# An audio tower: the output projection one iteration later, slots rearranged, weights prepared inside the attention block

## The chip, the core and the metric

The kernel runs on one core of a Trainium2 chip. A core has TensorE (PE; its weight loads are listed as PEld), VectorE (DVE), ScalarE (ACT), GpSimd (POOL) and SyncE (SP), which here issues most DMAs. Each engine runs its own instructions in order, and they wait for one another by semaphores. The metric is device time in microseconds, the median of several runs.

## The reference

`x` is (32, 128, 375): 32 batches of 128 channels over 375 times. Three parts follow one another.

```python
h = ewma(x) @ W.T + b                      # forward and backward scans, 128 -> 256 channels
h = h + attention(layernorm(h))            # 16 heads of 16 channels, 8 key heads, 375 x 375 scores
h = h + feed_forward(layernorm(h))         # gate and up 256 -> 1024, silu, down 1024 -> 256

def attention(x):
    q, k, v = (bitlinear(x, w, b) for each)         # activations to 8 bits, weights to -1, 0, 1
    p = softmax(q @ k.T / 4)
    return bitlinear(layernorm(p @ v) * g + b, wo, bo)

def weight_quant(w):
    scale = 1 / clip(mean(abs(w)), 1e-5)            # so a weight needs its total first
    return clip(round(w * scale), -1, 1) / scale
```

## The kernel before

The kernel has three blocks. `prepare_weights` loads all seven weights, adds up their absolute values (VectorE and ScalarE, one matmul with ones to add over partitions), and makes them ternary; the large ones, for the feed-forward part, are saved to DRAM in bf16. `attention_stage` does the embedding and the attention of all batches, and `feed_forward_stage` the rest. `resid`, in SBUF, holds h of all batches (three tiles of 125 times each).

`attention_stage` is pipelined over batches. In iteration `it` the engines work on several batches, each at its own stage: `EMBED` on batch it + 3 (scans, embedding, centring, 8-bit integers), `PROJECT` on it + 2 (turning x, queries, keys, values, splitting them into three bf16 parts, saving them to DRAM), `MAXIMA` on it + 1 (the largest score of each row), `SCORES` on it (scores, exps, heads), `OUTPUT` on it - 1 (turning the heads back, layernorm, 8-bit integers, output projection). Iterations -3 to 0 and 29 to 32 are written out, 1 to 28 are a loop over pairs.

An iteration has 12 steps n (a group of four heads and a tile of 125 times each). In a step TensorE does four maximum matmuls (u = 0 to 3, L526) into the two halves of `maxima_ps`, four score matmuls in two pairs (L543, k = 0, 1) and the eight matmuls of heads of the step before (L559). VectorE takes each maximum (L717), and ScalarE the exps of each pair (L592). All else that needs PSUM shares one bank, `work_ps`: it is used in *slots*, two to a step (slot 2n at the step's start, 2n + 1 in its middle), in the order of the list `USES`. Each slot is filled by TensorE and emptied by ScalarE or VectorE, and the next slot waits for that. x0 and x1 turn the tokens' integers; qkv0 to qkv2 project; kT, q0T, q1T turn keys and queries; shift0 and shift1 turn the maxima; back0 to back2 turn the heads back; tok01 and tok2 embed (tiles 0 and 1 together); a0 and a1 turn the integers of the heads; wo01 and wo2 project them.

The work between slots stands in tables `extras` by (step, position) of ScalarE and VectorE, and GpSimd's in a fixed order in its `iteration`. The ones named here: `scan` (forward, backward), `centre_heads`, `square_heads`, `scale_heads` (L813), `square_affine`, `largest_head`, `head_factors` (needs GpSimd's `gain_of_heads`, L961 to L965), `centre_tokens`, `square_tokens`, `largest_token`, `token_factors`; on GpSimd `split_shift`, `split_parts` (L919 to L925), `scale_values`, `add_value_bias` (L890), `add_bias` (L979), `multiply_norm`, `gain_of_norm` (L954, L956), `quantise_heads`, `quantise_tokens`.

Queries and keys go through DRAM: SyncE saves the parts when split (`save_keys`, `save_queries`) and loads them as stacks (`load_stack`) for the next iteration's maxima.

## Time and profile before

| what | value |
|---|---|
| median of 3 runs | 1851.7 us (1842.22 to 1851.89) |
| the profiled execution | 1852.62 us, span 1850.8 us, mean granted clock 0.981 |
| busy PE | 1609.7 us (87%) |
| busy DVE | 1471.8 us (80%) |
| busy ACT | 1358.0 us (73%) |
| busy POOL | 1086.1 us (59%) |
| DMA | 139.57 MB, mean 75 GB/s |

Busy times are shares of the whole span, over three stages with different limits: some 31 us of weights, the attention up to about 1395 us, the feed-forward part behind it. A row of the timeline gives the start, the duration, the engine with its line and operation, what is written and read, the shapes, how many instructions are merged, and in brackets the engine's idle time before and what ended it.

### The profile page before, as it was taken

The numbers are of one execution on the slowest core, as the hardware profiler recorded it, in microseconds if no ns is written. First come the engines' busy times: TensorE is split into PE (matmuls) and PEld (weight loads), VectorE is DVE, ScalarE is ACT, GpSimd is POOL, SyncE is SP. The second block draws the span as 40 slices with busy tenths as digits, with TensorE's granted clock in tenths as the row PEclk, the third lists the DMA queues.
The fourth block names the chain that finished last, engine by engine and source line by source line (L and its number), as shares of the span: only waits on it lengthen the run. The fifth ranks groups of instructions, "written<-read, shape, count | busy, mean of one in ns | idle before, by whom it ended". The sixth has DMA issues, their size and how long they took to land. (4 is left out here: it accounts for less than half of the span.)

```text
span 1850.8 us, 38440 instructions
## 1 busy us (share of the span) xinstructions
PE 1609.7 (87%) x10466; PEld 945.8 (51%) x10466; DVE 1471.8 (80%) x3622; ACT 1358.0 (73%) x2701; POOL 1086.1 (59%) x1742
## 2 busy tenths in 40 slices
PE   0489999999999999999999999999983989898987
PEld 0244455555455554454555445554432666666665
DVE  4378888888888888888888888888733778777875
ACT  3237877878877787877787887787673777777775
POOL 1335656666656656665666665665424676777774
PEclk9999999999999999999999999999895999999999
DMA  3223332333332333333333333233200001011011
GB/s 143 79 81 94 98 101 81 97 95 93 95 102 81 93 99 89 97 96 88 91 99 83 96 103 91 81 97 92 77 2 34 26 25 33 27 31 29 29 32 35
DMA packets 115014, 139.57 MB, mean 75 GB/s; under 512 B 8581, under 2 KB 101349, under 8 KB 114466
## 3 DMA queue, kind: packets, MB, share of 16 engines
q1 hardware_dynamic: 114978, 139.15, 26.8%
q8 instruction: 16, 0.26, 0.1%
q14 instruction: 20, 0.16, 0.0%
HBM read 68.81 MB, written 70.31 MB: 75 GB/s over the span
## 5 line engine op out<-in xcount | busy, mean ns | idle before, releaser
L717 DVE TENSOR_REDUCE maxima<-maxima_ps 125x1 f32<-125x375 f32 x1536 | 793.3, 541 | 113.8 <-PE maxima_ps L526 105.6
L592 ACT ACTIVATE probs<-scores_ps 125x750 f32<-125x750 f32 x768 | 590.0, 791 | 65.6 <-PE scores_ps L543 61.6
L526 PE MATMUL maxima_ps<-k_stack,q_stack 96*125 96x375 bf16 x1536 | 543.1, 360 | 78.3 <-DVE maxima L717 62.9
L526 PEld LDWEIGHTS maxima_ps<-k_stack,q_stack 96*125 96x125 bf16 x1536 | 209.3, 137 | 451.5 <-DVE maxima L717 340.0
L543 PE MATMUL scores_ps<-q_stack,k_stack 99*125 99x375 bf16 x1536 | 378.7, 328 | 2.1 <-ACT probs L592 1.8
L559 PE MATMUL heads_ps<-probs,values 125*32 125x375 f32 x3072 | 325.9, 496 | 0.0
L543 PEld LDWEIGHTS scores_ps<-q_stack,k_stack 99*125 99x125 bf16 x1536 | 211.1, 139 | 33.6 <-ACT probs L592 7.2
L1247 DVE SCALAR_TENSOR_TENSOR f_product<-gate_up_ps,f_gate_up_scale,f_silu 125x512 f32<-125x512 f32 x192 | 138.4, 748 | 83.3 <-ACT f_silu L1189 82.5
L1126 PE MATMUL gate_up_ps<-f_gu,f_x_ints_t 128*125 128x512 bf16 x768 | 184.7, 383 | 0.6 <-ACT f_x_ints_t L1208 0.6
L1317 POOL TENSOR_SCALAR f_product_ints<-f_product,f_product_small 125x1024 f32<-125x1024 f32 x96 | 107.6, 1121 | 81.9 <-DVE f_product_small L1264 81.9
L949 POOL TENSOR_TENSOR attn<-attn,w_vec 125x256 f32<-125x256 f32 x96 | 69.8, 728 | 112.5 <-ACT square_junk L638 112.4
L1189 ACT ACTIVATE f_silu<-gate_up_ps,f_gate_up_scale 125x512 f32<-125x512 f32 x192 | 128.5, 686 | 9.4 <-PE gate_up_ps L1126 3.3
L1126 PEld LDWEIGHTS gate_up_ps<-f_gu,f_x_ints_t 128*125 128x125 bf16 x768 | 102.7, 138 | 49.5 <-issue 3.3
L1196 ACT ACTIVATE f_product_t<-turned_ps 128x1000 bf16<-128x1000 f32 x96 | 95.6, 996 | 38.1 <-PE turned_ps L1137 38.1
L1255 DVE TENSOR_REDUCE f_product_amax<-f_product 125x1 f32<-125x1024 f32 x96 | 116.9, 1217 | 2.2
L1137 PE MATMUL turned_ps<-w_ident,f_product_ints 125*128 125x125 f32 x768 | 102.2, 276 | 15.9 <-POOL f_product_ints L1317 15.7
L620 ACT ACTIVATE channels<-work_ps,w_qk_bias,w_scale 128x375 f32<-128x375 f32 x96 | 63.4, 661 | 67.7 <-PE work_ps L456 67.7
L615 ACT ACTIVATE qkv_tokens<-work_ps,token_scale 125x512 f32<-125x512 f32 x96 | 65.9, 687 | 54.3 <-PE work_ps L476 51.2
L559 PEld LDWEIGHTS heads_ps<-probs,values 125*32 125x32 f32 x3072 | 60.7, 108 | 88.1 <-issue 87.3
L1146 PE MATMUL down_ps<-f_down,f_product_t 128*125 128x256 bf16 x768 | 99.7, 273 | 2.2 <-ACT f_product_t L1196 2.2
L1137 PEld LDWEIGHTS turned_ps<-w_ident,f_product_ints 125*128 125x128 f32 x768 | 83.0, 141 | 31.7 <-POOL f_product_ints L1317 31.6
L925 POOL TENSOR_TENSOR parts<-channels,parts 128x375 bf16<-128x375 f32 x96 | 85.0, 885 | 17.6 <-POOL parts L923 17.4
(132 smaller groups left out, 2687.3 us busy)
## 6 DMA issues: line engine op xcount, KB each, us to landing
q_stack<-q_scratch SPq DMA_DIRECT2D x64, 562.5 KB, 4.7
q_scratch<-parts SPq DMA_DIRECT2D x64, 281.2 KB, 3.2
k_stack<-k_scratch SPq DMA_DIRECT2D x64, 281.2 KB, 5.2
q_scratch<-parts SPq DMA_DIRECT2D x64, 187.5 KB, 3.8
out<-f_result SPq DMA_DIRECT2D x32, 375.0 KB
k_scratch<-parts SPq DMA_DIRECT2D x32, 281.2 KB, 3.3
x_sb<-x SPq DMA_DIRECT2D x32, 187.5 KB, 4.7
k_scratch<-parts SPq DMA_DIRECT2D x32, 187.5 KB, 3.8
```

Of the source, the lines that this page charges most:

```text
L526: nc.tensor.matmul(maxima_ps[0:P, u % 2, 0:T], q_stack[parity][0:ROWS, head, tile_cols(t)], k_stack[parity][0:ROWS, head // 2, :], start=T ...
L543: last = nc.tensor.matmul(scores_ps[0:P, k, g, 0:T], k_stack[parity][:, 2 * q + k, tile_cols(t)], q_stack[parity][:, 4 * q + 2 * k + g, :] ...
L559: last = nc.tensor.matmul(heads_ps[32 * i:32 * (i + 1), 0:T], values[parity][:, t, 2 * q + i // 2, :], probs[:, t, i, :], start=(t == 0), ...
L592: nc.scalar.activation(probs[:, n % TILES, 2 * k:2 * k + 2, :], scores_ps[0:P, k, :, 0:T], ACT.Exp, scale=float(D) ** -0.5).then_inc(probs ...
L717: nc.vector.tensor_reduce(maxima[:, t, head:head + 1], maxima_ps[0:P, u % 2, 0:T], axis=AX.X, op=ALU.max)\
L1126: last = nc.tensor.matmul(gate_up_ps[0:P, c, which, :], x_ints_t[parity][:, half, tile_cols(t)], gu[:, half, c0:c0 + CHUNK], start=(half = ...
L1137: last = nc.tensor.transpose(turned_ps[:, i, P * j:P * (j + 1)], product_ints[:, t, c0:c0 + 128], w.ident[0:P, 0:P])
L1146: last = nc.tensor.matmul(down_ps[0:P, 0:E], product_t[:, j, :], down_w[:, j, :], start=(j == 0), stop=(j == NJ - 1))
L1189: nc.scalar.activation(silu[:, c, :], gate_up_ps[0:P, c, 0, :], ACT.Silu, scale=gate_up_scale[parity][:, 0, t:t + 1]).then_inc(silu_ready, 1)
L1247: nc.vector.scalar_tensor_tensor(out=product[:, t, CHUNK * c:CHUNK * (c + 1)], in0=gate_up_ps[0:P, c, 1, :], scalar=gate_up_scale[parity][ ...
L1255: nc.vector.tensor_reduce(product_amax[:, col], product[:, t, :], axis=AX.X, op=ALU.max, apply_absolute_value=True).then_inc(product_amax_ ...
L1317: ts(product_ints[:, t, :], product[:, t, :], product_small[:, 1, t:t + 1], MAGIC, ALU.mult, ALU.add)\
```

## The change

- A sixth stage `CLOSE` (batch it - 2) takes wo01 and wo2: the output projection of a batch runs one iteration after its a0 and a1, at slots 15 and 20. `out_scale` has two buffers by parity. One more iteration stands at the end, and two more are written out ahead of the loop, which has 13 pairs and not 14.
- The slots have a new order: back0 to back2 in slots 5, 6, 7; embedding in three slots of one tile each (tok0, tok1, tok2 in 8, 11, 13); qkv0 in 2, shift1 in 3, q1T in 16, shift0 in 18, a0 and a1 in 21 and 22.
- The tables of ScalarE and VectorE are rearranged to go with it; on GpSimd `add_bias` goes first, `add_value_bias` to just ahead of `quantise_tokens`.
- `prepare_weights` is gone. Its tensors lie in late tiles of `resid` that are written last. The small weights are loaded first on SyncE, the large ones by ScalarE's queue. The small ones are totalled at the start of iteration -3 and made ternary at its step 2; the large ones are totalled and rounded at the start of iteration -2, made ternary by ScalarE at the start of -1, and saved by DMAs that ScalarE issues. SyncE and VectorE wait for that at iteration 0.

```diff
-SCORES, MAXIMA, PROJECT, EMBED, OUTPUT = 0, 1, 2, 3, -1
+SCORES, MAXIMA, PROJECT, EMBED, OUTPUT, CLOSE = 0, 1, 2, 3, -1, -2
 USES = [
     (0, "x0", PROJECT),
     (1, "x1", PROJECT),
-    (2, "shift1", SCORES),
-    (3, "back0", OUTPUT),
-    (4, "qkv0", PROJECT),
-    (5, "back1", OUTPUT),
-    (6, "qkv1", PROJECT),
-    (7, "qkv2", PROJECT),
-    (8, "back2", OUTPUT),
-    (9, "tok01", EMBED),
+    (2, "qkv0", PROJECT),
+    (3, "shift1", SCORES),
+    (4, "qkv1", PROJECT),
+    (5, "back0", OUTPUT),
+    (6, "back1", OUTPUT),
+    (7, "back2", OUTPUT),
+    (8, "tok0", EMBED),
+    (9, "qkv2", PROJECT),
     (10, "kT", PROJECT),
-    (11, "tok2", EMBED),
+    (11, "tok1", EMBED),
     (12, "q0T", PROJECT),
-    (13, "q1T", PROJECT),
-    (16, "shift0", MAXIMA),
-    (20, "a0", OUTPUT),
-    (21, "a1", OUTPUT),
-    (22, "wo01", OUTPUT),
-    (23, "wo2", OUTPUT),
+    (13, "tok2", EMBED),
+    (15, "wo01", CLOSE),
+    (16, "q1T", PROJECT),
+    (18, "shift0", MAXIMA),
+    (20, "wo2", CLOSE),
+    (21, "a0", OUTPUT),
+    (22, "a1", OUTPUT),
 ]
...
-    for it in range(-EMBED, 1):
+    for it in range(-EMBED, 3):
         iteration(it, it % 2)
-    with engine.Fori(0, (B - EMBED - 1) // 2) as pair:
+    with engine.Fori(0, (B - EMBED - 3) // 2) as pair:
...
         @block.scalar
...
                 elif name in ("a0", "a1"):
+                    if name == "a0" and later:
+                        act.wait_ge(filled["wo2"], b)
...
             def centre_tokens(t, d):
                 if t == 0:
-                    wait_alone(act, emptied["tok2"], d + 1, passed)
                     if not isinstance(d, int) or d > 0:
                         wait_alone(act, filled["x1"], d, passed)
+                wait_alone(act, emptied[f"tok{t}"], d + 1, passed)
...
                 (0, 1): [(copy_heads, QUADS - 1, OUTPUT)],
-                (2, 1): [(centre_heads, 0, OUTPUT), (square_heads, 0, OUTPUT), (centre_heads, 1, OUTPUT)],
-                (3, 1): [(copy_heads, 0, SCORES)],
-                (4, 0): [(square_heads, 1, OUTPUT)],
-                (4, 1): [(centre_heads, 2, OUTPUT), (square_heads, 2, OUTPUT)],
-                (6, 0): [(centre_tokens, 0, EMBED)],
-                (6, 1): [(copy_heads, 1, SCORES)],
-                (7, 0): [(centre_tokens, 1, EMBED), (centre_tokens, 2, EMBED)],
-                (8, 0): [(square_affine, 0, OUTPUT), (square_affine, 1, OUTPUT), (square_affine, 2, OUTPUT)],
-                (8, 1): [(square_tokens, 0, EMBED), (square_tokens, 1, EMBED), (square_tokens, 2, EMBED)],
+                (2, 0): [(centre_heads, 0, OUTPUT)],
+                (2, 1): [(square_heads, 0, OUTPUT)],
+                (3, 0): [(centre_heads, 1, OUTPUT)],
+                (3, 1): [(centre_heads, 2, OUTPUT), (copy_heads, 0, SCORES), (square_heads, 1, OUTPUT), (square_heads, 2, OUTPUT)],
+                (4, 0): [(centre_tokens, 0, EMBED)],
+                (5, 1): [(square_tokens, 0, EMBED), (centre_tokens, 1, EMBED)],
+                (6, 1): [(copy_heads, 1, SCORES), (square_affine, 0, OUTPUT), (square_affine, 1, OUTPUT)],
+                (7, 0): [(centre_tokens, 2, EMBED), (square_tokens, 1, EMBED)],
+                (7, 1): [(square_affine, 2, OUTPUT)],
+                (8, 1): [(square_tokens, 2, EMBED)],
                 (9, 1): [(copy_heads, 2, SCORES)],
...
+                if isinstance(it, int) and it == -PROJECT:
+                    total_halves(WU, 0)
+                    total_halves(WD, 1)
...
+                if isinstance(it, int) and it == -MAXIMA:
+                    make_ternary(WG)
+                    make_ternary(WU)
+                    make_ternary(WD)
+                    act.wait_ge(big_done, 3)
+                    act.dma_start(gu_scratch, gu_b).then_inc(big_saved, 16)
+                    act.dma_start(down_scratch, down_b).then_inc(big_saved, 16)
...
         @block.vector
...
                 (0, 1): [(scan, 0, EMBED)],
-                (1, 3): [(scan, 1, EMBED)],
-                (5, 0): [(scale_heads, 0, OUTPUT)],
-                (5, 3): [(scale_heads, 2, OUTPUT)],
-                (6, 0): [(scale_heads, 1, OUTPUT)],
-                (7, 1): [(largest_head, 0, OUTPUT), (largest_head, 1, OUTPUT)],
-                (7, 3): [(largest_head, 2, OUTPUT), (largest_token, 1, EMBED)],
-                (8, 0): [(largest_token, 0, EMBED)],
-                (8, 3): [(head_factors, 0, OUTPUT)],
-                (10, 0): [(largest_token, 2, EMBED)],
-                (10, 1): [(token_factors, 0, EMBED)],
+                (1, 1): [(scan, 1, EMBED)],
+                (4, 2): [(scale_heads, 0, OUTPUT)],
+                (5, 0): [(scale_heads, 1, OUTPUT)],
+                (5, 3): [(largest_token, 0, EMBED)],
+                (6, 1): [(scale_heads, 2, OUTPUT)],
+                (6, 3): [(largest_head, 0, OUTPUT)],
+                (7, 2): [(largest_head, 1, OUTPUT)],
+                (8, 2): [(largest_head, 2, OUTPUT)],
+                (9, 0): [(head_factors, 0, OUTPUT)],
+                (9, 2): [(largest_token, 1, EMBED)],
+                (10, 1): [(largest_token, 2, EMBED)],
+                (10, 2): [(token_factors, 0, EMBED)],
...
+                if isinstance(it, int) and it == -EMBED:
+                    dve.wait_ge(constants_set, CONSTANTS)
+                    total_small()
+                if isinstance(it, int) and it == -PROJECT:
+                    total_big()
+                    round_big()
+                if isinstance(it, int) and it == 0:
+                    dve.wait_ge(big_saved, 32)
                 for n in range(STEPS):
-                    slot(2 * n, it)
+                    if isinstance(it, int) and it == -EMBED and n == 2:
+                        scale_small()
+                        dve.wait_ge(vectors_loaded, 48)
+                    slot(2 * n, it, parity)
...
         @block.gpsimd
...
+                if live(it, OUTPUT):
+                    add_bias(o)
                 if live(it, SCORES):
                     split_shift(1, s)
                 if live(it, MAXIMA):
                     scale_values(m, 1 - parity)
                     split_parts(2, m)
-                    add_value_bias(m, 1 - parity)
                 if live(it, EMBED):
                     add_scans(d)
                 if live(it, OUTPUT):
-                    add_bias(o)
-                    multiply_norm((0, 1), o)
+                    multiply_norm((0,), o)
+                    multiply_norm((1,), o)
                     gain_of_norm(o)
                     multiply_norm((2,), o)
...
                 if live(it, EMBED):
                     gain_of_tokens(d)
+                if live(it, MAXIMA):
+                    add_value_bias(m, 1 - parity)
+                if live(it, EMBED):
                     quantise_tokens(d)
```

The functions that prepare the weights are the old ones, cut up: `total_small` and `total_big` are the old totals, `scale_small` and `round_big` the old scaling and rounding passes on VectorE, `total_halves` and `make_ternary` ScalarE's.

## Rows read from the trace of the kernel before

**Rows 1.** Windows by step: us, busy PE, PEld, DVE, ACT, POOL. Step 3; all twelve.

```profile
445.23:448.32 3.09, 3.09 (x22) 1.64 (x20) 2.33 (x5) 3.04 (x7) 2.43 (x2) 1.00 0.12 38
...
sum 39.64, PE 37.03 PEld 20.00 DVE 34.93 ACT 31.79 POOL 24.61; mean PE 3.09 PEld 1.67 DVE 2.91 ACT 2.65 POOL 2.05
```

**Rows 2.** Waits of TensorE in that iteration: us in total, times, longest us.

```profile
PE maxima_ps L526 <- DVE maxima L717: 1.7, 3, 1.0
PE work_ps L456 <- POOL shift_parts L910: 0.4, 1, 0.4
PE work_ps L503 <- DVE resid L769: 0.3, 1, 0.3
```

**Rows 3.** Timeline of VectorE in that iteration.

```profile
440.74 0.26 DVE L755 RECIPROCAL sum_inverse<-work_ps 125x16 f32<-125x16 f32 x1 [0.21 <-PE work_ps L456]
...
441.38 1.14 DVE L717 TENSOR_REDUCE maxima<-maxima_ps 125x1 f32<-125x375 f32 x2
442.44 1.02 DVE L734 TENSOR_TENSOR_SCAN backward<-w_decay,x_ends,x_sb 128x375 f32<-128x375 f32 x1
...
453.63 0.94 DVE L813 SCALAR_TENSOR_TENSOR attn<-attn,a_small,w_vec 125x256 f32<-125x256 f32 x1 [0.20 <-POOL a_small L956]
454.50 0.53 DVE L717 TENSOR_REDUCE maxima<-maxima_ps 125x1 f32<-125x375 f32 x1
454.95 0.41 DVE L743 SCALAR_TENSOR_TENSOR resid<-work_ps,w_vec 125x256 f32 x1
...
458.04 2.56 DVE L717 TENSOR_REDUCE maxima<-maxima_ps 125x1 f32<-125x375 f32 x5
460.52 0.73 DVE L776 TENSOR_REDUCE u_amax<-attn 125x1 f32<-125x256 f32 x2
...
466.34 0.16 DVE L787 SCALAR_TENSOR_TENSOR a_small<-a_small 125x3 f32<-125x3 f32 x1 [0.80 <-POOL a_small L965]
...
466.69 1.56 DVE L717 TENSOR_REDUCE maxima<-maxima_ps 125x1 f32<-125x375 f32 x3
```

**Rows 4.** Timeline of GpSimd in that iteration.

```profile
436.43 0.21 POOL L902 TENSOR_SCALAR shift_rest<-maxima 125x24 f32<-125x24 f32 x1 [3.64 <-DVE maxima L717]
...
445.16 1.81 POOL L979 TENSOR_TENSOR resid<-resid,w_vec 125x768 f32 x1
...
452.45 0.20 POOL L954 TENSOR_SCALAR a_small<-a_squares 125x3 f32<-125x3 f32 x1 [0.91 <-ACT square_junk L638]
```

**Rows 5.** Timeline of ScalarE in that iteration.

```profile
451.21 0.51 ACT L633 ACTIVATE attn<-attn,a_sum 125x256 f32<-125x256 f32 x1
```

**Rows 6.** Timelines of SyncE's queue and of TensorE, to the next iteration's first maximum.

```profile
463.28 1.43 SPq L401 DMA_DIRECT2D q_scratch<-parts  x3
...
468.31 0.42 SPq L411 DMA_DIRECT2D k_stack<-k_scratch  x1
...
475.35 0.32 PE L526 MATMUL maxima_ps<-k_stack,q_stack 96*125 96x375 bf16 x1
```

**Rows 7.** DMA issues of the page: KB each, median us to landing.

```profile
k_stack<-k_scratch SPq DMA_DIRECT2D x64, 281.2 KB, 5.2
```

**Rows 8.** Timelines of VectorE and TensorE at the start.

```profile
11.59 2.29 DVE L226 TENSOR_REDUCE sums<-gu_f 128x1 f32<-128x2048 f32 x1 [5.07 <-DMA gu_f<-gu_t]
...
19.11 1.29 DVE L242 TENSOR_SCALAR gu_f<-gu_f,inverse 128x2048 f32<-128x2048 f32 x1
...
26.49 1.01 DVE L248 TENSOR_SCALAR qkv_f<-qkv_f,inverse 128x512 f32<-128x512 f32 x3
...
40.03 0.42 DVE L743 SCALAR_TENSOR_TENSOR resid<-work_ps,w_vec 125x256 f32<-125x256 f32 x1 [3.84 <-PE work_ps L465]
...
50.12 0.86 PE L456 MATMUL work_ps<-w_ident,h_centred 125*128 125x125 f32 x3 [8.04 <-POOL h_centred L942]
...
80.56 0.89 PE L526 MATMUL maxima_ps<-k_stack,q_stack 96*125 96x375 bf16 x2 [5.72 <-DMA k_stack<-k_scratch]
```

**Rows 9.** One line's instructions, L813: durations min/median/max in ns.

```profile
L813 DVE SCALAR_TENSOR_TENSOR attn<-attn,a_small,w_vec x96: 471/803/949, 175.4 to 1395.2; 125x256 f32<-125x256 f32 x96
```

More of the change, by code:

```diff
@@ L52 @@
 MAGIC = 12582912.0
+LATE = 60
 SPREAD = float(E)
@@ L135, in prepare_weights @@
         inverse = sb("inverse", [128, 7], FP32)
-        ones = sb("ones", [128, 128], FP32)
-        loaded = [sem(f"w_loaded{i}") for i in range(4)]
+        source = {WQ: qkv_f[:, :, 0:E], WK: qkv_f[:, :, E:E + KV], WV: qkv_f[:, :, E + KV:E + 2 * KV], WO: wo_f[:, :, :],
+                  WG: gu_f[:, :, 0:INNER], WU: gu_f[:, :, INNER:2 * INNER], WD: down_f[:, :, :]}
+        ternary = {WQ: w.qkv[:, :, 0:E], WK: w.qkv[:, :, E:E + KV], WV: w.qkv[:, :, E + KV:E + 2 * KV], WO: w.wo[:, :, :],
+                   WG: gu_b[:, :, 0:INNER], WU: gu_b[:, :, INNER:2 * INNER], WD: down_b[:, :, :]}
@@ L310, in attention_stage @@
         a_ints_t = sb("a_ints_t", [128, HALVES, T], BF16)
-        out_scale = sb("out_scale", [P, 1, TILES], FP32)
+        out_scale = [sb(f"out_scale{p}", [P, 1, TILES], FP32) for p in range(2)]
         h_small = sb("h_small", [P, 6, TILES], FP32)
@@ L760, in take_heads, with project_out @@
                     accum_out=a_sum[:, t:t + 1]).then_inc(emptied[name], 1)
-            def project_out(name, o):
+            def project_out(name, o, parity):
                 dve.wait_ge(filled[name], o + 1)
@@ L805, in slot @@
                 elif name.startswith("wo"):
-                    project_out(name, b)
+                    project_out(name, b, parity)
             def scale_heads(t, o):
@@ L864, in iteration @@
                             if live(it, stage):
-                                work(which, it + stage)
+                                work(1 - parity if work is head_factors else which, it + stage)
             run_iterations(dve, iteration)
```

291 lines of the change are left out of this document (147 added, 144 removed).

## The prediction

> **What bounds the kernel now.** I read the page first, then a table of one iteration by step, then the waits of TensorE in that iteration, and last the timelines of each engine and of SyncE's queue. The profiled execution took 1852.6 us, 0.9 us above the median of the three runs shown (1851.7), so sums against it hold for the median too.
>
> Some 28 of the iterations (it = 1 to 28) carry all five stages and last 39.6 us each, so some 1110 us of the span are one iteration repeated. In one of them [rows 1] TensorE is busy 37.0 us, VectorE 34.9, ScalarE 31.8 and GpSimd 24.6: no engine is full, TensorE and VectorE come closest. They are chained step by step: `maxima_ps` has two buffers, so TensorE can be two maximum matmuls ahead of VectorE and no more. The reader should see in [rows 2] that TensorE stands still 2.4 us per iteration: 1.7 on VectorE's maxima, 0.4 on the shift parts of GpSimd, 0.3 on the bank that `project_out` empties.
>
> The iteration is therefore set by the larger of two loads in each step, as far as a two-deep buffer can't even them out. **TensorE's load:** a step with two slots that is not held by VectorE takes 3.09 us (step 3 in [rows 1], where VectorE is busy only 2.33); a step with one slot I put at 2.65, one without at 2.2 (both estimates: 0.44 less per slot, the share of a qkv slot). **VectorE's load:** four maxima at 0.496 each (five from 458.04 to 460.52 in [rows 3]) are 1.98 us per step, plus what is placed in it. From starts to next starts in [rows 3]: taking heads 0.64, a largest-value 0.33 (two in 0.73, overlapped), scaling heads 0.87 with a neighbour on GpSimd, factors 0.35, a scan about 1.0; an embedding or output tile 0.41 as shown, some 0.35 to 0.4 overlapped.
>
> Larger of the two, before, steps 0 to 11: 3.1, 3.56 (heads 0 and a scan), 3.09, 3.09, 3.6 (TensorE: back2 and two embedding tiles), 3.92 (two head scalings and an embedding), 3.2, 3.4 (four largest-values), 2.65, 2.2, 2.9, 3.19 = 37.9 us. The measured 39.64 is 1.74 more, of which 0.80 is `head_factors` waiting for GpSimd [rows 3], 0.4 the shift and 0.3 the bank [rows 2]. So 0.25 has no name. That closeness is why I trust the method for the order after.
>
> **The change, iteration.** The instructions are the same in number and size, apart from embedding in three fills; they are placed elsewhere.
> - Step loads after, by the same figures: 3.1, 3.0, 3.09, 3.26 (heads 1 and 2), 3.1, 3.41 (scaling, embedding, largest-value), 3.36, 3.12 (two output tiles, a largest-value), 2.7, 2.66, 3.15, 2.55 = 36.5 us: 1.4 less, because the largest-values and scalings are one to a step.
> - `head_factors`, at step 9 now, waits no longer. The affine squares stand at steps 6 and 7, not 8, a step of some 3 us earlier against a wait of 0.80: GpSimd has the gain some 2 us before VectorE asks. Minus 0.80; without that slack it is back.
> - shift1 moves half a step back, behind qkv0: minus 0.4. wo01 and wo2 no longer stand in neighbouring slots: minus 0.3.
> - New: all three heads are turned in 1.5 steps, and ScalarE now does three centrings, a copy and two squares in step 3, and its exps behind `centre_heads` 0 at step 2 wait for VectorE. `scale_heads` 0 has moved to step 4. Before, the last square's chain was a centring at 451.21, GpSimd at 452.45 and VectorE at 453.63 after a 0.20 wait [rows 3 to 5]. After, I count exps, centring, copy and two squares (some 2.5 us) plus 1.4 to the gain, with ScalarE about 1.1 late: 5.0 us, where VectorE is there after 4.3. That is 0.7 of wait; from nothing to 1.5; I take 0.85 with the bank turn-round of qkv2 before kT, which falls at the same place. Behind it on VectorE stand the maxima, so TensorE has it too.
> - `add_bias` (1.81 [rows 4]) is first on GpSimd. It fills the gap in which GpSimd waited for step 11's maxima; `add_value_bias` fills the one before `quantise_tokens`. I take nothing for both; without the cover they would cost up to their length.
> - Sum: 36.5 + 0.25 + 0.85 = 37.6 us against 39.64, so 2.0 us per iteration, **56 us over 28**. Bounds: 0.95 (a wait of 1.1 more) to 2.8 (none).
>
> The price of scalings and scans is uncertain. `scale_heads` took 0.471 us at least, 0.803 in the median and 0.949 at most [rows 9]; I charge 0.64 to 0.87, so whatever slows it is in the sum. *SBUF — State Buffer* in the Trainium skill, section "Who interferes with whom", says that a VectorE instruction with two SBUF inputs and a GpSimd one that reads SBUF exclude each other for a whole instruction; the trace's range agrees in direction, and by the rule alone the moved scan would also stand behind GpSimd's split of the queries. That is the port rival below.
>
> **The change, start.** Before, all seven weights are made ternary ahead of everything: the first embedding is at 40.03, the first x turn at 50.12, the first maximum at 80.56 [rows 8]. After, x is asked for behind only the two small weights. The two megabytes of gate and up weights land by 11.59 [rows 8] with all ahead in one queue; sharing with them, I put x at 9 us, two scans end at 11, and the small weights' three passes (1.0 us each for three pieces [rows 8], with the output weight some 4 in all) put the first embedding at 15.5 and, 10.1 us on, the x turn at 25.6. At the next iteration the large weights stand ahead: a total of 2.3, so the turn is at 28; then two passes of three (19.11 to 26.49, 7.4 us) on VectorE ahead of the scans, which makes the embedding some 3 us late, plus 1.5 for its three fills. TensorE, ScalarE and then the split and the k_stack load wait for it in turn. First maximum at 28 + 30.4 + 4.5 = 63 instead of 80.56: **17 us** gained. Bounds 10 (the loads share poorly, x and vectors 7 us late) to 20. ScalarE's ternary passes fall where TensorE waits for the first k_stack: nothing. The added closing iteration holds only wo01 and wo2 of the last batch, which end the same chain as before: nothing.
>
> Forecast: 1852.6 - 56 - 17 = **1780 us**.
>
> **Rivals.**
> 1. *The wait moves.* The head chain is late by 1.1 us more at `scale_heads`, or ScalarE's exps stall TensorE at step 3: 0.95 us per iteration, 27 + 17, 1809 us. For it: ScalarE's step 3 would hold 3.7 us of work against 3.26. Against: its next steps are light.
> 2. *The loads bind.* The first maximum of an iteration (475.35) comes 12.1 us after the queries' save is issued (463.28); the k_stack load, issued at 468.31, takes 0.4 and 5.2 to land: 473.9, 1.4 us to spare [rows 6, 7]. If the split does not come earlier in the iteration, only 1.4 can be gained: 39 + 17, 1796 us. Against: kT comes earlier, and its split then no longer queues behind `multiply_norm` on GpSimd.
> 3. *The port.* The scans and scalings meet GpSimd's longer operations and cost 0.7 more in all per iteration: 36 + 17, 1800 us.
> 4. *It gains nothing*: the waits of 1 and 3 together and loads that eat the start; 1846 to 1855.
> 5. *Slower, on GpSimd's order.* `add_bias` now stands ahead of the shift and of `scale_values`, for which qkv0's drain on ScalarE waits, with the exps behind it. It decides from 2.0 + 17/28 = 2.6 us of wait per iteration; at 3.3 it is 1852.6 + 36 - 17 = 1872 us. For it: 1.81 us put into one engine's order. Against: before, GpSimd stood idle 3.64 us there [rows 4]; `add_bias` waits for nothing.
>
> **How the numbers follow.** The forecast (37.0 to 38.3 us per iteration; 1760 to 1800) 0.58; rival 1 0.14; 2 0.10; 3 0.08; 4 0.05; 5 0.05. A measurement of this kernel tells about 0.5% (9 us) from no change. Faster by more than that: 0.58 + 0.14 + 0.10 + 0.08 = 0.90; within it 0.05; slower 0.05. The range leaves out 4 and 5 and reaches from no new wait with the whole start (1852.6 - 79 - 20, some 1753) to rival 1 with a poor start and one wait more: 1825.
>
> **What would show it.** Right: steady iterations of 37 to 38 us; no wait of `head_factors` on GpSimd; TensorE's waits for maxima near 1 us; the first maximum near 63 us. Wrong: a wait of `scale_heads` over 1.5 us, TensorE waiting for the k_stack load in the middle iterations, ScalarE held at qkv0 for `scale_values`, or the first maximum after 72 us.

## The result, and the profile after

| what | before | after |
|---|---|---|
| median | 1851.53 us (4 runs) | **1746.55 us** (4 runs, 1744.86 to 1749.47) |
| ratio | | 0.9446 [0.9413, 0.9479] |
| profiled execution, its span, mean granted clock | 1852.62, 1850.8, 0.981 | 1744.86, 1743.0, 0.987 |

The change makes the kernel 105 us faster; the two profiled executions, on which the tables by stretch rest, differ by 107.8. The forecast was 1780 us with a range down to 1753; the result lies 6 us below the range. The mechanism and the sign were right; the sum was too small.

To see where the time went I split the span at three points that both traces show: the issue of x of batch 4 (about where the full iterations begin), the issue of x of batch 31 (27 iterations later, where the embedding's last loads end), and the first instruction of the feed-forward block, `x_negmean`. The rows of the changed kernel: the issue for batch 4 on SyncE's queue, x's line with its first and last issue, and the feed-forward's first instruction.

```profile
136.88 0.36 SPq L320 DMA_DIRECT2D x_sb<-x  x1
...
L320 SPq DMA_DIRECT2D x_sb<-x x32: 328/363/454, 1.8 to 1137.3; - x32
...
L1324 DVE TENSOR_SCALAR f_x_negmean<-resid_sum x1: 211/211/211, 1301.3 to 1301.3; 125x96 f32<-125x96 f32 x1
```

| stretch | before, us | after, us | gained | forecast |
|---|---|---|---|---|
| up to x of batch 4 | 152.89 | 136.88 | 16.0 | 17 |
| 27 iterations | 1076.8 (39.88 each) | 1000.4 (37.05 each) | 76.4 (2.83 each) | 2.0 each, 54 |
| from x of batch 31 to the feed-forward block | 179.3 | 164.0 | 15.3 | 2 |
| the rest | 441.8 | 441.7 | 0.1 | 0 |

The forecast's 28 iterations are the 27 of the second row and one more, which lies behind x of batch 31; so 2 of its 56 us belong to the third row. The start came as forecast, the loop's term was too small by 0.8 us per iteration, and some 13 us came from the last iterations, which I had priced at nothing beyond that.

**One iteration.** Windows of steps 1, 5, 6 and 8 and the sum of all twelve (busy PE, PEld, DVE, ACT, POOL; granted clock; DMA share and GB/s), beside [rows 1]:

```profile
402.47:405.86 3.39, 3.20 (x22) 1.49 (x21) 3.38 (x6) 2.80 (x6) 2.82 (x5) 1.00 0.00 0
...
415.38:419.10 3.72, 3.22 (x22) 1.82 (x22) 3.66 (x8) 3.43 (x7) 2.39 (x5) 1.00 0.34 85
419.10:422.11 3.01, 3.01 (x22) 1.64 (x20) 2.81 (x9) 2.36 (x5) 2.13 (x6) 1.00 0.13 42
...
425.19:428.29 3.10, 3.02 (x21) 1.39 (x20) 3.06 (x8) 3.10 (x8) 1.75 (x4) 1.00 0.50 155
...
sum 36.93, PE 36.09 PEld 19.52 DVE 34.87 ACT 31.61 POOL 24.23; mean PE 3.01 PEld 1.63 DVE 2.91 ACT 2.63 POOL 2.02
```

VectorE's, ScalarE's and GpSimd's busy times are those of before within 0.4 us. What shrank is TensorE's idle time, 39.64 - 37.03 = 2.6 to 36.93 - 36.09 = 0.8 us, and its busy time by 0.9 (the ends of matmuls are modelled, so the two are not sharply apart). Its waits in that iteration, beside [rows 2], and the row of the second one:

```profile
PE maxima_ps L432 <- DVE maxima L663: 0.5, 1, 0.5
PE work_ps L363 <- ACT qkv_tokens L534: 0.2, 1, 0.2
```

```profile
404.31 0.34 PE L363 MATMUL work_ps<-w_ident,shift_parts 125*24 125x125 bf16 x3 [0.19 <-ACT qkv_tokens L534]
```

The 0.5 sits in step 5, the longest step, behind the new wait that the prediction named: `scale_heads` at step 4 waits for GpSimd's gain. The 0.2 is in step 1: shift1 waits until ScalarE has emptied the bank of qkv0. VectorE, beside [rows 3], and GpSimd, beside [rows 4]:

```profile
404.30 1.54 DVE L680 TENSOR_TENSOR_SCAN backward<-w_decay,x_ends,x_sb 128x375 f32<-128x375 f32 x1
...
415.44 0.95 DVE L759 SCALAR_TENSOR_TENSOR attn<-attn,a_small,w_vec 125x256 f32<-125x256 f32 x1 [0.46 <-POOL a_small L981]
...
429.43 0.15 DVE L733 SCALAR_TENSOR_TENSOR a_small<-a_small 125x3 f32<-125x3 f32 x1
```

```profile
398.59 1.82 POOL L1004 TENSOR_TENSOR resid<-resid,w_vec 125x768 f32 x1
...
404.15 0.90 POOL L946 TENSOR_TENSOR channels<-channels,parts 128x375 f32<-128x375 f32 x1 [0.18 <-POOL parts L944]
...
415.38 0.73 POOL L974 TENSOR_TENSOR attn<-attn,w_vec 125x256 f32<-125x256 f32 x1
...
429.78 1.39 POOL L995 TENSOR_SCALAR attn<-attn,a_small 125x256 f32<-125x256 f32 x3 [2.20 <-DVE a_small L735]
```

`head_factors` (429.43) has no bracket: its wait of 0.80 is gone, and now GpSimd waits for VectorE. The scaling at 415.44 takes 0.95 us where the shortest takes 0.47. The gain that it waits for is followed on GpSimd at once by a product on the heads (415.38), so the scaling starts together with that product; what this costs is told under the third rival below.

**The start**, beside [rows 8]. The four small totals, the first embedding, the first x turn, the first maximum:

```profile
11.27 1.93 DVE L804 TENSOR_REDUCE sums<-resid 128x1 f32<-128x512 f32 x4 [9.56 <-DMA resid<-wo_t]
...
20.80 0.43 DVE L689 SCALAR_TENSOR_TENSOR resid<-work_ps,w_vec 125x256 f32<-125x256 f32 x1 [0.74 <-PE work_ps L372]
...
31.15 0.87 PE L363 MATMUL work_ps<-w_ident,h_centred 125*128 125x125 f32 x3
...
68.05 0.89 PE L432 MATMUL maxima_ps<-k_stack,q_stack 96*125 96x375 bf16 x2 [8.02 <-DMA k_stack<-k_scratch]
```

The small weights landed only at 11.27, since the large loads on ScalarE's queue shared with them (experiment 11 takes these away and has 5.83). The embedding is 5 us later than I had put it (15.5) and the first maximum 5 us later (63).

### The profile page after: what moved, and what is told of

Same layout as the page of the kernel before. It is cut to its first block and busy times, and to the rows that moved or that the text cites. A ratio compares the mean times of both kernels' runs of the same rounds, so it can differ in the third digit from the quotient of the medians.

```text
span 1743.0 us, 38366 instructions
## 1 busy us (share of the span) xinstructions
PE 1574.6 (90%) x10468; PEld 926.2 (53%) x10468; DVE 1465.3 (84%) x3624; ACT 1352.2 (78%) x2701; POOL 1074.2 (62%) x1742
## 5 line engine op out<-in xcount | busy, mean ns | idle before, releaser
L432 PE MATMUL maxima_ps<-k_stack,q_stack 96*125 96x375 bf16 x1536 | 545.1, 358 | 36.5 <-DVE maxima L663 21.5
L465 PE MATMUL heads_ps<-probs,values 125*32 125x375 f32 x3072 | 321.9, 491 | 0.9 <-ACT probs L509 0.5
L449 PEld LDWEIGHTS scores_ps<-q_stack,k_stack 99*125 99x125 bf16 x1536 | 206.9, 137 | 33.8 <-ACT probs L509 7.8
L946 POOL TENSOR_TENSOR channels<-channels,parts 128x375 f32<-128x375 f32 x96 | 84.7, 882 | 17.6 <-POOL parts L944 17.6
```

What stands on the lines that cost most here:

```text
L432: nc.tensor.matmul(maxima_ps[0:P, u % 2, 0:T], q_stack[parity][0:ROWS, head, tile_cols(t)], k_stack[parity][0:ROWS, head // 2, :], start=T ...
L449: last = nc.tensor.matmul(scores_ps[0:P, k, g, 0:T], k_stack[parity][:, 2 * q + k, tile_cols(t)], q_stack[parity][:, 4 * q + 2 * k + g, :] ...
L465: last = nc.tensor.matmul(heads_ps[32 * i:32 * (i + 1), 0:T], values[parity][:, t, 2 * q + i // 2, :], probs[:, t, i, :], start=(t == 0), ...
```

## The experiments

The first columns are medians and ratios to before. The last three are read from each kernel's trace as above. Kernels further down are the changed kernel with the edit shown, unless the text says otherwise.

| kernel | median, us | ratio [interval] | x of batch 4 | iteration | end |
|---|---|---|---|---|---|
| before | 1851.5 | | 152.89 | 39.88 | 179.3 |
| after | 1746.55 | 0.9446 [0.9413, 0.9479] | 136.88 | 37.05 | 164.0 |
| start_alone | 1840.79 | 0.9937 [0.9915, 0.9959] | 141.65 | 39.93 | 178.1 |
| old_order_squares | 1802.72 | 0.9739 [0.9725, 0.9752] | 141.89 | 38.82 | 168.8 |
| heads_spread | 1767.11 | 0.9535 [0.9504, 0.9567] | 138.41 | 37.93 | 164.1 |
| affine_late | 1764.44 | 0.9549 [0.9531, 0.9568] | 133.20 | 37.77 | 165.9 |
| largest_together | 1762.86 | 0.9515 [0.9483, 0.9548] | 136.82 | 37.69 | 165.3 |
| wo_back | 1762.52 | 0.9517 [0.9485, 0.9549] | 134.73 | 37.62 | 166.6 |
| two_fills | 1753.90 | 0.9481 [0.9468, 0.9494] | 141.18 | 37.21 | 165.0 |
| scan_later | 1753.85 | 0.9490 [0.9471, 0.9508] | 134.82 | 37.45 | 164.6 |
| pool_order_back | 1741.66 | 0.9426 [0.9408, 0.9444] | 131.81 | 37.02 | 163.2 |
| start_reordered | 1740.08 | 0.9399 [0.9386, 0.9413] | 134.16 | 37.08 | 163.0 |
| three_edits | 1733.04 | 0.9363 [0.9350, 0.9377] | 132.67 | 36.90 | 162.4 |
| scaling_and_pool | 1732.07 | 0.9358 [0.9340, 0.9375] | 132.99 | 36.72 | 162.1 |
| scaling_and_start | 1727.45 | 0.9337 [0.9317, 0.9357] | 127.75 | 36.71 | 162.7 |
| **scaling_later** | **1727.21** | 0.9346 [0.9328, 0.9364] | 137.39 | 36.56 | 161.0 |

Of the column for batch 4 only steps above some 6 us should be read: it differs by up to 6.6 us among kernels whose edit does not touch the start (131.81 to 138.41).

**1. The start without the order.** The list of slots, both tables of extras, GpSimd's order and the embedding's two fills are those of before; the projection's stage is that of OUTPUT again:

```diff
-SCORES, MAXIMA, PROJECT, EMBED, OUTPUT, CLOSE = 0, 1, 2, 3, -1, -2
+SCORES, MAXIMA, PROJECT, EMBED, OUTPUT, CLOSE = 0, 1, 2, 3, -1, -1
```

> Only the weights are prepared in the attention block; slots, extras, GpSimd's order and the projection's iteration are those of before. Theory (start and order are separate gains, the last iterations gain through the order): 16 us less than before, some 1836 us; iterations still 39.6 us; from the last embedding's x to the feed-forward block still 179 us. Rival (the end gains because the weights have moved): 16 + 15 us less, some 1821 us, with the end at 164 us. Rival (part of the start's gain comes from the new order): above 1840 us.

1840.8 us: 11 us gained, 5 fewer than expected. Iterations and end are those of before. So the weights' move itself is worth 11 us; the loop and nearly the whole end (14.1 of 15.3) come from the order. The other 5 us that the changed kernel gains ahead of batch 4 are within the spread of that column.

**2. In the old order, the squares half a step earlier.** This is start_alone with one more line moved.

```diff
-                (8, 0): [(square_affine, 0, OUTPUT), (square_affine, 1, OUTPUT), (square_affine, 2, OUTPUT)],
+                (7, 1): [(square_affine, 0, OUTPUT), (square_affine, 1, OUTPUT), (square_affine, 2, OUTPUT)],
```

> The kernel with only the weights prepared in the attention block (start_alone: 1840.8 us), and in it one more edit: ScalarE's three squares of the scaled heads half a step earlier, behind the exps of step 7 instead of the first exps of step 8. Theory (the wait of the output's factors on GpSimd, 0.8 us per iteration there, costs TensorE 0.7, and in the last iterations it also lets TensorE's granted clock fall): 0.7 us less in each of 27 iterations, some 19 us, and 3 to 8 us less behind the last embedding's x, where the granted clock stays at 1.0 near the factors of batch 28: 1813 to 1820 us. Rival (the wait is hidden in the old order by waits that take its place): 1836 to 1842 us. Rival (the loop gains, the end does not, because the clock falls for another reason): 1820 to 1824 us with 178 us at the end.

38 us from moving three squares: more than any theory gave. The iteration falls by 1.10 us, not by 0.7, and the end by 9.3. Most of the excess shows in the granted clock. Windows of 1 us in start_alone around the wait of `head_factors`: TensorE is busy 0.30 us of the first, and behind it the granted clock falls to 0.50, the lower level (1.2 GHz), for some 3 us:

```profile
694.00:695.00 1.00, 0.30 (x1) 0.13 (x1) 0.98 (x3) 1.00 (x2) 0.88 (x2) 1.00 0.00 0
695.00:696.00 1.00, 1.00 (x9) 0.16 (x8) 0.65 (x2) 0.14 (x1) 0.83 (x4) 0.64 0.00 0
696.00:697.00 1.00, 1.00 (x8) 0.72 (x5) 0.19 (x1) 0.48 (x1) 0.80 (x2) 0.50 0.47 72
...
698.00:699.00 1.00, 1.00 (x6) 0.75 (x5) 0.96 (x4) 0.63 (x1) 0.00 (x0) 0.66 1.00 237
699.00:700.00 1.00, 1.00 (x13) 0.40 (x11) 0.97 (x5) 0.76 (x3) 0.46 (x1) 1.00 1.03 239
```

This happens in 5 of the 27 iterations of start_alone (mean granted clock 0.96 in each, 1.00 in the others), in 3 of before, and in none of old_order_squares or of the changed kernel. In start_alone it is every fourth iteration from the tenth on. Such an iteration and the one behind it last 1.5 us longer than two others (40.49 against 39.72 us each, the first of the 27 left out), which is 0.29 us per iteration over the 27. The wait itself then gave 0.8, about its length.

**3. The heads apart.**

```diff
-    (2, "qkv0", PROJECT),
-    (3, "shift1", SCORES),
-    (4, "qkv1", PROJECT),
-    (5, "back0", OUTPUT),
-    (6, "back1", OUTPUT),
+    (2, "shift1", SCORES),
+    (3, "back0", OUTPUT),
+    (4, "qkv0", PROJECT),
+    (5, "back1", OUTPUT),
+    (6, "qkv1", PROJECT),
```

> Changed kernel with the three turns of the heads apart again (shift1, back0, qkv0, back1, qkv1 in slots 2 to 6 as before, back2 stays in 7). Theory (each step costs the larger load of TensorE and VectorE): step 1 holds a scan, heads 0 and four maxima on VectorE, 3.6 to 4.1 us against TensorE's 3.1, and step 3 is relieved by 0.2; the scaling's wait of 0.5 falls away. 0 to 0.5 us more per iteration: 1747 to 1762 us. Rival (the turns in a row only pay by earlier heads): the chain behind back2 is as early, so no change, 1746 us. Rival (heads in a row cost, for ScalarE's step 3 holds six pieces of work): faster, 1735 us.

0.88 us more per iteration, above all theories. TensorE's waits from 137 to 1136 us, 26.3 iterations, show the greater part: two that the changed kernel does not have, the shift's and a turn-round of the bank, in which qkv0 waits until VectorE, busy with the scan and the maxima, has taken heads 0. Together they are 20.2 us, 0.77 per iteration; the 0.2 of shift1 for qkv0 falls away in return, which leaves about 0.6 of the 0.88:

```profile
PE maxima_ps L432 <- DVE maxima L663: 13.1, 27, 0.5
PE work_ps L382 <- DVE attn L703: 11.3, 25, 0.5
PE work_ps L363 <- POOL shift_parts L935: 8.9, 25, 0.4
```

I had expected the scaling's wait of 0.5 to fall away. It did not (13.6 us in 26 waits), so it is not the price of the turns in a row.

**4. The squares late, in the changed kernel.**

```diff
-                (6, 1): [(copy_heads, 1, SCORES), (square_affine, 0, OUTPUT), (square_affine, 1, OUTPUT)],
-                (7, 1): [(square_affine, 2, OUTPUT)],
+                (6, 1): [(copy_heads, 1, SCORES)],
+                (8, 0): [(square_affine, 0, OUTPUT), (square_affine, 1, OUTPUT), (square_affine, 2, OUTPUT)],
```

> Changed kernel with ScalarE's three squares of the scaled heads all at step 8 again. Theory (the early squares are what took away the wait of the output's factors on GpSimd): the gain of heads ends some 3 us later, behind VectorE's factors at the start of step 9: a wait of 0.8 to 1.5 us per iteration is back on VectorE, and TensorE has it too; 1768 to 1785 us. Rival (in the changed kernel VectorE asks late enough, the slack covers the step): no wait, 1746 us.

The wait is back, and 0.72 us per iteration with it, a little less than the theory's 0.8, so the median lies 4 us below the theory's range. VectorE's waits from 137 to 1136 us, which hold 26 of these:

```profile
DVE a_small L733 <- POOL a_small L990: 18.6, 26, 0.9
```

The granted clock stays at 1.00 there, and here the wait costs its own length, 0.72 us.

**5. The largest-values in clusters.**

```diff
-                (6, 3): [(largest_head, 0, OUTPUT)],
-                (7, 2): [(largest_head, 1, OUTPUT)],
-                (8, 2): [(largest_head, 2, OUTPUT)],
+                (7, 1): [(largest_head, 0, OUTPUT), (largest_head, 1, OUTPUT)],
+                (7, 3): [(largest_head, 2, OUTPUT), (largest_token, 1, EMBED)],
...
-                (9, 2): [(largest_token, 1, EMBED)],
```

> Changed kernel with the largest-values in clusters again: heads 0 and 1 behind the second maximum of step 7, heads 2 and token 1 behind its fourth. Theory (step loads): VectorE's step 7 grows to 4.1 us (four maxima 2.0, two output tiles 0.75, four largest-values 1.3) against TensorE's 3.1, and steps 6 and 9 give back 0.3 to 0.5: 0.4 to 0.7 us more per iteration, 1758 to 1766 us. Rival (the two-deep buffer and the light steps behind it even the cluster out): no change, 1746 us.

0.64 us more per iteration, inside the theory's 0.4 to 0.7. The same instructions, in clusters, are not evened out by the two-deep buffer.

**6. The projection in its own iteration.** CLOSE is given the stage of OUTPUT again, as in experiment 1.

```diff
-    (15, "wo01", CLOSE),
...
-    (20, "wo2", CLOSE),
-    (21, "a0", OUTPUT),
-    (22, "a1", OUTPUT),
+    (20, "a0", OUTPUT),
+    (21, "a1", OUTPUT),
+    (22, "wo01", OUTPUT),
+    (23, "wo2", OUTPUT),
```

> Changed kernel with the output projection in its own iteration again: a0, a1, wo01, wo2 in slots 20 to 23 as before, nothing in slot 15. Theory (the projection's place pays in the loop and at the end): the bank's turn-round at wo01 to wo2 to x0 is back (0.3) and step 11 has three output tiles and four maxima on VectorE, 3.2 us against 2.6 for TensorE: 0.5 to 0.9 us more per iteration and 5 to 15 us at the end, 1765 to 1785 us. Rival (the loop doesn't care where the projection stands, only the last iterations do): 1750 to 1762 us with iterations of 37.0. Rival (neither): 1746 us.

0.57 us per iteration, inside the theory's range, but the bank's turn-round is only 0.23 of it (6.2 us of TensorE's waits in the 27 iterations). Another 0.32 (8.6 us) is TensorE waiting at a0 for GpSimd's integers of the heads, which the theory did not name. The total is a little less than expected, because the end loses only 2.6 us. The end's 15 us is not the projection's.

**7. The backward scan later.**

```diff
-                (1, 1): [(scan, 1, EMBED)],
+                (1, 3): [(scan, 1, EMBED)],
```

> Changed kernel with the backward scan behind the fourth maximum of step 1, as before, not the second. Theory (the scan's 1.54 us instead of 1.0 is sharing with GpSimd's split of the queries, which goes on there): beside the split's last pieces the scan still takes 1.3 to 1.6 us, no gain: 1744 to 1750 us. Rival (the stretch hangs on the place alone): 1.0 us and 0.3 to 0.5 us less per iteration, 1733 to 1738 us. Rival (the later sum of the scans makes the embedding and the norm late): 1755 us or more.

The scan's rows in the changed kernel and in this one (durations min/median/max in ns); before, the median was 1.016 us.

```profile
L680 DVE TENSOR_TENSOR_SCAN backward<-w_decay,x_ends,x_sb x32: 973/1541/1600, 14.2 to 1146.4; 128x375 f32<-128x375 f32 x32
```

```profile
L680 DVE TENSOR_TENSOR_SCAN backward<-w_decay,x_ends,x_sb x32: 973/1109/1224, 14.1 to 1157.7; 128x375 f32<-128x375 f32 x32
```

So the stretch hangs on the place, against my theory, but the shorter scan gains nothing: an iteration is 0.40 us longer. Behind the fourth maximum the scan stands ahead of heads 0, and ScalarE's `centre_heads` 0 waits 1.3 us for VectorE, not 0.9, with the exps behind it. That this is where the 0.40 goes is likely, not shown: TensorE's waits for maxima grow by 0.2 us per iteration (18.8 against 13.4 us in all).

**8. The first scaling later.**

```diff
-                (4, 2): [(scale_heads, 0, OUTPUT)],
+                (4, 3): [(scale_heads, 0, OUTPUT)],
```

> Changed kernel with the first head scaling behind the fourth maximum of step 4, not the third, so that a maximum fills VectorE's idle 0.46 us. Theory (that wait is on the chain of TensorE and VectorE): up to 0.46 us less per iteration, 1733 to 1742 us, TensorE's wait for maxima smaller. Rival (step 5 is bound by VectorE's load anyway): the scaling lands in step 5, no change, 1746 us. Rival (ScalarE's chain behind the scalings becomes late): slower by 3 us or more.

1727.2 us: the fastest single edit, and 6 us below the theory's best. VectorE, beside the row at 415.44 above, and GpSimd's product on the heads there:

```profile
448.91 0.55 DVE L663 TENSOR_REDUCE maxima<-maxima_ps 125x1 f32<-125x375 f32 x1 [0.52 <-PE maxima_ps L432]
449.38 0.49 DVE L759 SCALAR_TENSOR_TENSOR attn<-attn,a_small,w_vec 125x256 f32<-125x256 f32 x1
449.79 0.53 DVE L663 TENSOR_REDUCE maxima<-maxima_ps 125x1 f32<-125x375 f32 x1
450.24 0.47 DVE L759 SCALAR_TENSOR_TENSOR attn<-attn,a_small,w_vec 125x256 f32<-125x256 f32 x1
```

```profile
448.86 0.72 POOL L974 TENSOR_TENSOR attn<-attn,w_vec 125x256 f32<-125x256 f32 x1
```

The wait is gone, and the scaling takes 0.49 us, not 0.95, for it now starts when the product has only 0.2 us left. VectorE has so much to spare now that it waits for TensorE. The iteration gains 0.49 us, 13 us over 27, and the end 3. The edit takes away two things at once, a wait of 0.46 and a scaling longer by 0.46; no run separates them.

**9. GpSimd's order of before.**

```diff
-                if live(it, OUTPUT):
-                    add_bias(o)
...
                     split_parts(2, m)
+                    add_value_bias(m, 1 - parity)
                 if live(it, EMBED):
                     add_scans(d)
                 if live(it, OUTPUT):
+                    add_bias(o)
                     multiply_norm((0,), o)
...
-                if live(it, MAXIMA):
-                    add_value_bias(m, 1 - parity)
```

> Changed kernel with GpSimd's order of before: the bias of the residual ahead of the norm's products, the bias of the values right behind the split of the queries. Theory (both have cover at either place, 2.3 us of idle time ahead of the first product): ScalarE's wait of 0.6 for the scaled values at qkv0 goes, TensorE gets back 0 to 0.2 us of it per iteration, 1741 to 1748 us. Rival (the moves were needed): the sum of the scans is 1.0 to 1.6 us later, with it the embedding, and the first product 1.1 us later, with it the scalings: 0.5 to 1.5 us more per iteration, 1760 to 1787 us.

The iteration is unchanged (37.02), and the median's interval meets that of the changed kernel. I had expected ScalarE's wait for the scaled values at qkv0 to go. It is as long as ever (16.7 us in 27 iterations, 14.8 in the changed kernel), so `add_bias` does not cause it.

**10. The embedding in two fills.**

```diff
-    (8, "tok0", EMBED),
+    (8, "tok01", EMBED),
...
-    (11, "tok1", EMBED),
...
```

The code that fills and empties these slots goes back with it.

> Changed kernel with the embedding in two fills of the bank again: tiles 0 and 1 in slot 8, tile 2 in slot 13, slot 11 empty. Theory (step loads): step 4 then has two embedding tiles, a scaling and four maxima on VectorE, 3.5 us against TensorE's 3.1, and step 5, 3.7 us, loses a tile: between 0.1 us less and 0.3 us more per iteration, and at the start a fill less, 1742 to 1755 us. Rival (a fill less frees TensorE): 0.3 us less per iteration, 1738 us. Rival (the first scaling comes later behind the second tile, the chain behind it too): 1757 us or more.

0.16 us more per iteration and a later start in its trace; the medians' intervals meet. That three fills pay is likely, not shown. TensorE now waits for k_stack in 13 of the iterations (8.6 us in all).

**11. The start's loads in another order.** SyncE and VectorE wait for the saves at iteration 2, not 0.

```diff
                     sp.dma_start(w.qk_bias[:, :], qk_bias).then_inc(vectors_loaded, 16)
+                    sp.dma_start(gu_f, gu_t.rearrange("(h p) n -> p h n", p=128)).then_inc(big_loaded[0], 16)
+                    sp.dma_start(down_f, down_t.rearrange("(h p) n -> p h n", p=128)).then_inc(big_loaded[1], 16)
...
                     make_ternary(WD)
+                if isinstance(it, int) and it == 0:
                     act.wait_ge(big_done, 3)
...
-            act.dma_start(gu_f, gu_t.rearrange("(h p) n -> p h n", p=128)).then_inc(big_loaded[0], 16)
-            act.dma_start(down_f, down_t.rearrange("(h p) n -> p h n", p=128)).then_inc(big_loaded[1], 16)
```

> Changed kernel in which the large weights' loads are issued behind the small ones, x and the vectors on SyncE's queue, and their ternary forms are saved one iteration later, at it = 0, behind the first k_stack load. Theory (the small weights landed late, 11.3 us, because all loads shared, and the first k_stack load took 7 us beside the saves): first embedding at 15 to 17 us instead of 20.8, first maximum 4 to 7 us earlier; 1738 to 1743 us. Rival (the start hangs on the passes of the large weights on VectorE, and they come later with their loads): first maximum unchanged or later, 1746 us or more.

Its rows of the start: totals at 5.83 (11.27 above), first embedding at 16.60, first maximum 6.3 us earlier.

```profile
5.83 1.93 DVE L805 TENSOR_REDUCE sums<-resid 128x1 f32<-128x512 f32 x4 [4.12 <-DMA resid<-wo_t]
...
16.60 0.42 DVE L690 SCALAR_TENSOR_TENSOR resid<-work_ps,w_vec 125x256 f32<-125x256 f32 x1 [1.99 <-PE work_ps L374]
...
61.76 0.89 PE L434 MATMUL maxima_ps<-k_stack,q_stack 96*125 96x375 bf16 x2 [5.95 <-DMA k_stack<-k_scratch]
```

By batch 4 the difference is 2.7 us, less than the spread of that column. The medians differ by 6.5 us, with intervals that touch.

**12. Together.** three_edits is 8 + 9 + 11, scaling_and_pool is 8 + 9, scaling_and_start is 8 + 11.

> The edits of scaling_later, pool_order_back and start_reordered together in the changed kernel. Theory (they touch different stretches and add up): 1727 - 5 - 5 = 1717 us, 1712 to 1722. Rival (they share what they gain: with the scaling later, TensorE bounds the iteration at 36.5 us, and GpSimd's order changes nothing): 1722 to 1727 us. Rival (the bias of the values again stretches the scans' sum into the embedding): above 1727 us.

> The edits of scaling_later and pool_order_back together. Theory (with the scaling's wait gone the k_stack load is next, and GpSimd's order of before makes the keys' or queries' split later): TensorE waits for k_stack in 10 to 20 of the 27 iterations, 10 us or so in all, iterations 36.8 to 37.0 us against 36.56 of scaling_later: 1733 to 1740 us. Rival (the order of GpSimd is neutral, the loss of the three edits comes from the start's loads): 1722 to 1728 us.

> The edits of scaling_later and start_reordered together, GpSimd's order as in the changed kernel. Theory (the start and the loop are separate): 1727 - 6 = 1721 us, 1717 to 1724, iterations 36.5 us. Rival (the start's saves or loads make the loop's first k_stack loads late and the delay stays): 1727 us or more.

They do not add up: 1717 us was expected for three_edits and 1721 for scaling_and_start, and scaling_and_pool, at 1732, lies just below its theory's 1733 to 1740 us, with half of the k_stack wait that the theory had. None beats edit 8 alone, and the intervals of all four overlap with that of a neighbour. The iteration says more: 36.56 with edit 8, 36.72 with 8 and 9, 36.90 with all three. TensorE's waits for k_stack over the iterations, in the traces of these three in this order:

```profile
PE maxima_ps L432 <- DMA k_stack<-k_scratch: 3.1, 8, 1.1
```

```profile
PE maxima_ps L432 <- DMA k_stack<-k_scratch: 5.5, 10, 1.0
```

```profile
PE maxima_ps L434 <- DMA k_stack<-k_scratch: 11.3, 16, 1.8
```

In the changed kernel it is 2.0 us in two waits. So with the scaling's wait gone the k_stack load begins to bind, and 8.2 us more of that wait stand beside the 9.2 us (27 x 0.34) that three_edits loses in the loop. Why edits 9 and 11 lengthen it stays open: their own differences in the loop (0.15 each) are within what one profiled execution can tell. scaling_later and scaling_and_start are the fastest and not told apart; both beat the changed kernel by about 1.1%, with intervals clear of its own.

## Why the prediction was wrong, step by step

- **The bound: right.** TensorE and VectorE bound each other step by step. Experiment 5 changed only the spread of VectorE's load over the steps and moved the iteration by 0.64 us, inside what the step loads gave.
- **Loads after, 36.5 us, and 0.25 without a name: 36.75.** The iteration of scaling_later, where the new wait is gone, is 36.56. In sum the step loads were good to 0.2 us; step by step they were not, and that the misses cancel is luck. In the rows above step 1 takes 3.39 and not 3.0 (the scan took 1.54, not 1.0), step 8 3.10 and not 2.7, step 6 3.01 and not 3.36.
- **The new wait, 0.85: the mis-sized term of the loop.** It is there, at the place named, at 0.46 us on VectorE and 0.5 on TensorE; the edit that takes it away, and the scaling's stretch with it, gives 0.49 (experiment 8). The pieces of ScalarE gave 0.7, which was 0.2 too much, and the 0.15 for the bank turn of qkv2 to kT is not in the trace at all: kT does not wait. That is 0.36 us too much in each iteration, 10 us in all.
- **The iteration of before, 39.64: 0.24 too short.** The one I read was an undisturbed one; the mean of the 27 is 39.88, 6.5 us in all, part of it the three iterations in which the granted clock fell. With the 0.36 and the 0.2 above this makes the 0.8 us per iteration by which the loop's term was short.
- **`head_factors`, minus 0.80: right in the changed kernel, too small for what it cost before.** Put back into the changed kernel it costs 0.72 (experiment 4). Taken out of the old order it gives 1.10 (experiment 2), of which 0.29 is the granted clock that falls behind that wait in some iterations of the old order. The sum went by the wait alone.
- **shift1, minus 0.4, and the bank at wo01 and wo2, minus 0.3: right in kind.** The shift no longer waits for GpSimd, but half of that 0.4 is back, since shift1 now waits 0.2 for the bank of qkv0. Undoing the turns in a row costs 0.88, 0.34 of it the shift's wait; undoing the projection's move costs 0.57, 0.23 of it the bank's. Undoing heads, squares, clusters, projection, fills and the scan's place one by one gives 0.88 + 0.72 + 0.64 + 0.57 + 0.16 + 0.40 = 3.37, against 2.88 from start_alone to the changed kernel: the parts do not simply add up, and no single one made the gain.
- **`add_bias` and `add_value_bias` at nothing: right.** 37.02 with them back, 37.05 without.
- **The last iterations at nothing: wrong, 15.3 us, of which the forecast had 2 as its 28th iteration.** I looked only at what the closing iteration adds, not at what the last iterations lose. The lower bound of 1753 has the loop at 2.8 us per iteration, as measured; without these 13.3 us the result would be 1760, inside the range. Experiment 2 gives 9.3 of the 15.3 by removing the wait of `head_factors` alone. Before, with less to do, two of these iterations still took 39.5 and 40.5 us (from one last copy of heads to the next; 35.2 and 35.5 after), and the windows of 5 us around that wait in the first of them show the clock:

```profile
1300.00:1305.00 5.00, 3.98 (x25) 1.83 (x24) 3.38 (x12) 4.52 (x11) 3.35 (x6) 1.00 0.30 96
1305.00:1310.00 5.00, 4.42 (x22) 2.65 (x23) 2.97 (x7) 1.82 (x4) 1.39 (x3) 0.66 0.47 125
```

In old_order_squares windows of 5 us show 1.00 from x of batch 31 up to 1340 us, which is 19 us ahead of the feed-forward block. Which parts of the order give the other 6 us at the end stays open (start_alone has 1.2 of them); the single edits that undo a part of the order leave the end at 163.2 to 166.6.
- **The start, 17: 16.0 by batch 4, for partly other reasons.** The weights' move alone gives 11, by batch 4 and in the medians (experiment 1). The first maximum is 5 us later than I put it, because the small weights landed late (experiment 11 shows that they need not). The other 5 came with the order or are the spread of that column; no run shows which.
- **The rivals.** 1 (the wait moves by 1.1 more): no, it was shorter. 2 (loads bind): not in the changed kernel, but next in line. 3 (the port): the meetings came, their sum did not grow. The scan takes 0.5 us more, 1.541 against 1.016, and the scalings less, 0.617 against 0.803 [rows 9]; in the iterations read here scan and scalings together take 3.59 us, in that of before 3.49. The Trainium skill, *SBUF — State Buffer*, "Who interferes with whom", has such pairs exclude each other for a whole instruction. The trace agrees, to 0.2 us: the scan at 404.30 starts with 0.75 us of GpSimd's instruction (404.15) to go and is 0.57 above its shortest, 0.97; the scaling at 415.44 starts with 0.67 to go (415.38) and is 0.48 above 0.47; in scaling_later the one at 449.38 starts with 0.20 to go (448.86) and is 0.02 above. Each is longer by what is left of GpSimd's instruction, less 0.2 us. Taking the scan's stretch away did not pay (experiment 7); taking the first scaling's away paid together with its wait (experiment 8). 4 (nothing gained): no. 5 (GpSimd's order): ScalarE does wait 0.6 for the scaled values in each iteration, but TensorE loses at most 0.2 by it, and not through `add_bias`.

The failed steps, then, are two terms of the sum: the end of the attention at nothing, which was 13.3 us beyond the 28th iteration, and the new wait of 0.85 that was 0.46 to 0.5. Behind the first stands, for 9.3 us, the wait of `head_factors`, which sits in the last iterations too and there also cost clock. The lower bound of 1753 had the new wait at nothing and the start at its best, but no term for the end.

## What to carry to other kernels

Price a stall on the engine that sets the pace by its length, and then look at the granted clock behind it in several iterations and not one: here a wait of 0.8 us was worth 1.1 in the mean, 0.3 of it by the clock. In a pipelined loop, price the iterations ahead of and behind the steady ones too; what stalls a steady one can stall those as well. When a producer is late by less than one consumer instruction, try the consumer one of its own instructions later, and look at what the producer's engine starts next: here this took away a wait and a meeting of two instructions, and gave 19 us. It is no rule, though: the scan placed later (experiment 7) cost 0.4 us per iteration.

## What the runs showed of the hardware that was not expected

- Behind the same wait of `head_factors`, with the same instructions of TensorE ahead of it, the granted clock went to the lower level for about 3 us in some iterations and not in others: 5 of 27 in start_alone, 3 of 27 before. Behind an idle time of 1.21 us in the last iterations of before, the eight matmuls of heads took 1.36 us, where eight shortly before took 0.84:

```profile
1298.83 0.84 PE L559 MATMUL heads_ps<-probs,values 125*32 125x375 f32 x8
...
1305.58 0.38 PE L526 MATMUL maxima_ps<-k_stack,q_stack 96*125 96x375 bf16 x1 [1.21 <-DVE maxima L717]
1305.89 1.36 PE L559 MATMUL heads_ps<-probs,values 125*32 125x375 f32 x8
```

- The issue of x on SyncE, 0.33 to 0.45 us in the changed kernel, took 6.91 us for the second x when the two large loads had been issued just ahead of it on the same queue (start_reordered):

```profile
9.86 6.91 SPq L320 DMA_DIRECT2D x_sb<-x  x1
```

- The same scaling of 125x256 took 0.95 us at one place and 0.49 one maximum later; the same scan 1.54 and 1.11. At the slow places a GpSimd instruction had just started, a product on the heads (415.38) and one of the split of the queries (404.15), and VectorE's was longer by what was left of it less 0.2 us. A consumer that is released by GpSimd's gain starts together with GpSimd's next product, so such a wait brings the meeting with it. No run changed GpSimd's instruction by itself.
